# A written task order for one fused attention and local-transformer kernel, with weight splits in place and grouped score matmuls

## What was changed

The four streams, their rounds and the beam search go. The order of all 374 tasks is one written list of kinds, COURSE, in which the n-th mention of a kind is its n-th task; it may interleave tasks freely where the data allow it. The splits of the weights become tasks of that list (s_qkv twice, s_first, s_second, s_out, s_gate). Each weight now has a raw tile, which lies on the memory that its lo part takes: the lo part is written over the raw one, and no weight goes through a tile of another use. The loads that are needed later are issued in four portions, each behind the head copies of a pair of item 0 (p = 0 to 3). The durations in STEPS, from which `played` derives the banks, are other numbers. In a_st, the four or two precise matmuls of one head's bank follow each other, and the mask matmuls of both heads stand at the end of the group; their number and sizes stay as they were. Waits that only the shared staging tiles needed are gone.

```diff
-    "a_max": both([0.22, 0.18, 0.24]) + [("dve", us, (b // 2,), (), (b,)) for b, us in enumerate((0.74, 0.74, 0.52, 0.52, 0.62, 0.62))],
-    "a_neg": [("pe", 0.25, (), (0,), ()), ("act", 1.0, (0,), (), (0,))],
-    "a_st": both([0.97, 1.08, 0.54]) + [("act", us, (b // 2,), (), (b,)) for b, us in enumerate((0.72, 0.6, 0.6, 0.6, 0.4, 0.4))],
-    "a_pv": [("pe", 1.22, (), (0,), ()), ("dve", 0.65, (0,), (), (0,))],
-    "a_ot": [("pe", 0.46, (), (0,), ()), ("act", 0.74, (0,), (), ()), ("dve", 0.75, (1,), (), (0,))],
...
+              ("dve", 0.52, (1,), (), (3,)), ("dve", 0.65, (2,), (), (4,)), ("dve", 0.65, (2,), (), (5,))],
+    "a_neg": [("pe", 0.22, (), (0,), ()), ("act", 1.18, (0,), (), (0,))],
+    "a_st": [("pe", 1.03, (), (0, 1), ()), ("pe", 1.45, (), (2, 3), ()), ("pe", 0.66, (), (4, 5), ()),
+             ("act", 0.56, (0,), (), (0,)), ("act", 0.56, (0,), (), (1,)), ("act", 0.56, (1,), (), (2,)),
+             ("act", 0.56, (1,), (), (3,)), ("act", 0.35, (2,), (), (4,)), ("act", 0.35, (2,), (), (5,))],
+    "a_pv": [("pe", 1.27, (), (0,), ()), ("dve", 0.6, (0,), (), (0,))],
+    "a_ot": [("pe", 0.43, (), (0,), ()), ("act", 0.62, (0,), (), ()), ("dve", 0.67, (1,), (), (0,))],
...
+def played(order):
+
+    engines, slots, done, latest, taken_by = dict.fromkeys(HOP, 0.0), [0.0] * RING, {}, {}, []
+    for i, task in order:
+        steps = STEPS[task[0]]
...
-    for _ in range(sum(len(part) for part in STREAMS)):
-        found = []
-        for course in courses:
-            for side, n in enumerate(course.at):
...
+COURSE = """
+norm s_qkv f_first xt f_h s_first a_proj f_q f_v f_v f_v f_k a_max f_v a_v a_proj a_v f_qt f_q a_v a_neg a_v f_kt f_k
+a_st a_max f_qt f_q a_proj s_out a_pv a_neg f_kt f_k a_pv a_st a_max f_qt a_proj f_q a_ot a_neg f_kt f_k a_pv a_pv
+s_qkv a_st a_out f_qt a_max a_v f_kt a_v f_max a_ot a_pv a_pv f_max f_neg a_proj f_st f_neg f_max f_pv f_pv a_out f_st
+f_neg f_max f_ot f_pv f_pv s_gate f_st f_neg a_ot a_neg f_ot f_pv f_pv f_st norm a_out a_st f_ot f_pv f_pv f_first
+a_max f_ot f_h a_proj f_wo f_q f_v f_v f_k f_mean a_neg a_pv a_pv a_max f_var f_qt f_q a_st f_kt f_k f_v a_v a_proj
...
+f_st f_neg a_v out f_ot f_pv f_pv f_st a_out a_neg f_ot f_pv f_pv a_pv f_ot a_max a_ot f_wo a_st a_out f_mean a_neg
+a_pv a_pv f_var a_st f_rep a_ot a_pv a_pv f_gate a_out f_up f_up f_up a_ot f_down a_out out
+"""
...
+def read_course():
+
+    turns = {kind: iter(turns_of(kind)) for kind in STEPS}
+    return [next(turns[kind]) for kind in COURSE.split()]
+
+
+TAKEN = played(read_course())
...
 PLACE = {event: k for k, event in enumerate(ORDER)}
-assert len(PLACE) == len(ORDER) == sum(len(part) for part in STREAMS)
+assert len(PLACE) == len(ORDER) == sum(len(turns_of(kind)) for kind in STEPS)
...
     return {
-        "a_proj": lambda: [(i, ("xt",), 99)] + [(j, task, 2) for j, task, _ in pair_before(i, "a_st", at[0] - 2)],
-        "a_v": lambda: [(i, ("xt",), 99)] + pair_before(i, "a_pv", 2 * at[0] - 3, 1),
-        "a_out": lambda: [(i, ("a_ot", *at), 99)] + ([(i - 1, ("out",), 0)] if at[0] == PAIRS - 1 else []),
+        "a_proj": lambda: [(i, ("xt",), 99), (0, ("s_qkv", at[0] // 4), 99)] + [(j, task, 2) for j, task, _ in pair_before(i, "a_st", at[0] - 2)],
+        "a_v": lambda: [(i, ("xt",), 99), (0, ("s_qkv", at[0] // 2), 99)] + pair_before(i, "a_pv", 2 * at[0] - 3, 1),
...
 
-        Wqkv = [sb(f"Wqkv_{s}", [P, 3 * HEADS * HEAD], F32R) for s in ("hi", "lo")]
-        Wout = [sb(f"Wout_{s}", [P, PAIRS, DIM], F32R) for s in ("hi", "lo")]
-        Lqkv = [[sb(f"Lqkv{l}_{s}", [P, 3 * INNER], F32R) for s in ("hi", "lo")] for l in range(DEPTH)]
+        def split_weights(name, columns):
+
+            high = sb(f"{name}_hi", [P, columns], F32R)
+            with nc.sbuf_tensor(f"{name}_raw", [P, columns], F32) as raw:
+                pass
+            return high, sb(f"{name}_lo", [P, columns], F32R), raw
+
+        *Wqkv, Wqkv_raw = split_weights("Wqkv", 3 * HEADS * HEAD)
+        *Wout_flat, Wout_raw = split_weights("Wout", PAIRS * DIM)
+        Wout = [part[:, :].rearrange("p (c n) -> p c n", n=DIM) for part in Wout_flat]
+        Lqkv, Lqkv_raw = zip(*((parts, raw) for *parts, raw in (split_weights(f"Lqkv{l}", 3 * INNER) for l in range(DEPTH))))
         Lwo = sb("Lwo", [P, LPAIRS, DIM])
...
 
-        staging = [probs[0][:, 0:2 * SEQ], probs[1][:, 0:2 * SEQ], lprobs[0][:, :], lprobs[1][:, :]]
-        wqkv_pieces = [part[:, k * SEQ:(k + 1) * SEQ] for part in staging for k in range(part.shape[1] // SEQ)]
-        staged_Lqkv = ff[:, :, :].rearrange("p c n -> p (c n)")
-        staged_Lw1 = staged_Lqkv[:, 0:DEPTH * 2 * HID]
...
+        weights_in, weights_hi, weights_lo = (
+            [sem(f"{name}_{part}") for name in ("Wqkv", "Lqkv0", "Lqkv1", "Wout", "Lw1")] for part in ("in", "hi", "lo"))
+        pieces_in = [sem(f"Wqkv_piece{k}") for k in range(6)]
 
         HALF = [slice(j * HEAD, (j + 1) * HEAD) for j in range(2)]
         OTHER = HALF[::-1]
         heads = lambda ap: ap.rearrange("p (h d) -> p h d", d=HEAD)
         tiles_of = lambda ap: ap.rearrange("p (t n) -> p t n", t=TILES)
 
-        def weight_pieces(event):
-
-            if event == (0, ("f_h", 0)):
-                return whole_qkv[0], 0, [([w[:, k * SEQ:(k + 1) * SEQ] for w in Lqkv[0]], staged_Lqkv[:, k * SEQ:(k + 1) * SEQ])
-                                         for k in range(3)]
-            if event == (0, ("a_ot", 0)):
-                return staged_out, OUT_WEIGHTS, [
-                    ([w[:, 4 * k:4 * (k + 1), :].rearrange("p c n -> p (c n)") for w in Wout], staged_Wout[k])
-                    for k in range(2)]
-            if event == (0, ("f_v", 0, TILES - 1)):
-                return whole_qkv[1], 1, [
-                    ([w[:, k * SEQ:(k + 1) * SEQ] for w in Lqkv[1]], staged_Lqkv[:, k * SEQ:(k + 1) * SEQ]) for k in range(3)]
-            if event == (0, ("f_st", 0, 0)):
-                return staged_gates, GATE_WEIGHTS, [
-                    ([w[:, :] for w in Lw1[l]], staged_Lw1[:, l * 2 * HID:(l + 1) * 2 * HID]) for l in range(DEPTH)]
-            return None, None, []
+        def weight_pieces(task):
+
+
+            def thirds(pair, raw, pieces=range(3)):
+                return [[part[:, k * SEQ:(k + 1) * SEQ] for part in (*pair, raw)] for k in pieces]
+
+            return {"s_qkv": lambda: (0, thirds(Wqkv, Wqkv_raw, SPLIT_ORDER[3 * task[-1]:3 * task[-1] + 3])),
+                    "s_first": lambda: (1, thirds(Lqkv[0], Lqkv_raw[0])),
+                    "s_second": lambda: (2, thirds(Lqkv[1], Lqkv_raw[1])),
+                    "s_out": lambda: (3, thirds(Wout_flat, Wout_raw, range(2))),
+                    "s_gate": lambda: (4, [[part[:, :] for part in (*Lw1[l], Lw1_raw[l])] for l in range(DEPTH)])}[task[0]]()
...
+                    sp.dma_start(Wqkv_raw[:, k * SEQ:(k + 1) * SEQ], W_qkv[:, k * SEQ:(k + 1) * SEQ]).then_inc(pieces_in[k], 16)
 
             load(x_res[:, :, :], slice(0, 1), x_loaded)
             sp.dma_start(vecs[:, :], vectors[:, :]).then_inc(params, 16)
             projection_weights(SPLIT_ORDER[:3])
-            sp.dma_start(staged_Lqkv, wqkv[0]).then_inc(whole_qkv[0], 16)
             sp.dma_start(const_tables[:, 0:LAST_TABLES_A], tables_of[:, 0:LAST_TABLES_A].bitcast(BF16)).then_inc(masks_a_in, 16)
+            sp.dma_start(Lqkv_raw[0][:, :], wqkv[0]).then_inc(weights_in[1], 16)
             turn_tables(0)
             sp.dma_start(yT[:, :], head_scales.broadcast_to([P, DEPTH * 4 * HEAD])).then_inc(scales_in, 16)
-            projection_weights(SPLIT_ORDER[3:])
-
-            def later_weights():
-                sp.dma_start(const_tables[:, LAST_TABLES_A:], tables_of[:, LAST_TABLES_A:].bitcast(BF16)).then_inc(masks_f_in, 16)
-                for k in range(2):
-                    sp.dma_start(staged_Wout[k], W_out[:, k * SEQ:(k + 1) * SEQ]).then_inc(staged_out, 16)
-                output_weights(0)
-                down_weights(0)
+
+            def later_weights(p):
+                if p == 0:
+                    for k in range(2):
+                        sp.dma_start(Wout_raw[:, k * SEQ:(k + 1) * SEQ], W_out[:, k * SEQ:(k + 1) * SEQ]).then_inc(weights_in[3], 16)
+                elif p == 1:
+                    projection_weights(SPLIT_ORDER[3:])
+                    sp.dma_start(const_tables[:, LAST_TABLES_A:], tables_of[:, LAST_TABLES_A:].bitcast(BF16)).then_inc(masks_f_in, 16)
+                    sp.dma_start(Lqkv_raw[1][:, :], wqkv[1]).then_inc(weights_in[2], 16)
+                elif p == 2:
+                    for l in range(DEPTH):
+                        sp.dma_start(Lw1_raw[l][:, :], w1[l]).then_inc(weights_in[4], 16)
+                elif p == 3:
+                    output_weights(0)
+                    for l in range(DEPTH):
+                        down_weights(l)
...
                 place((upper, slice(0, 2)), slice(0, 4, 3))
+                if i == 0:
+                    later_weights(p)
 
...
```

(93 more changed lines are left out.)

191 lines of the change are left out of this document (91 added, 100 removed).

## The program it belongs to

```python
def _layernorm(x, axis=-1, eps=1e-05):
    m = jnp.mean(x, axis=axis, keepdims=True)
    v = jnp.var(x, axis=axis, keepdims=True)
    return (x - m) / jnp.sqrt(v + eps)
...
# L0_attn_x: (16, 512, 128) f32, attention 16 heads of 64; local transformer DEPTH 2, 8 heads of 64, WINDOW 64
qkv = x @ W_qkv + b_qkv
Q, K, V = ...
scores = jnp.einsum('bqhi,bkhi->bhqk', Q, K) / jnp.sqrt(jnp.float32(HEAD_SIZE))
mask = jnp.triu(jnp.full((S, S), -10000.0, dtype=scores.dtype), k=1)
probs = jax.nn.softmax(scores + mask, axis=-1)
vals = jnp.einsum('bkhi,bhqk->bqhi', V, probs)
return vals @ W_out + b_out
...
def _layer(x, wqkv, qs, ksc, wo, lg, lb, w1, b1, w2, b2):
    h = shift_token(x)
    q, k, v = jnp.split(h @ wqkv, 3, axis=-1)
    q = l2norm(q) * qs
    k = l2norm(k) * ksc
    q, k = rotary_xpos(q, k)
    o = local_attention(q, k, v)        # causal, a window of 64
    x = x + o @ wo
    h = layernorm(shift_token(x)) * lg + lb
    a, g = jnp.split(h @ w1 + b1, 2, axis=-1)
    return x + (a * jax.nn.gelu(g, approximate=False)) @ w2 + b2
...
xn = _layernorm(x, axis=-1)
x = x + _L0_attn_ref(xn, ...) + _L0_ffn_ref(xn, ...)     # _L0_ffn_ref applies _layer twice
```

## The kernel as it stood

| | before |
| --- | --- |
| time, median of 3 runs | 440.8 us (438.38 to 442.23) |
| the profiled execution | 440.65 us, span of its slowest core 438.9 us |
| spans of the 8 cores | 430.6 to 438.9 us |
| TensorE (PE) busy | 367.9 us, 84% |
| PE weight loads (PEld) busy | 271.4 us, 62% |
| VectorE (DVE) busy | 301.8 us, 69% |
| ScalarE (ACT) busy | 226.4 us, 52% |
| GpSimd (POOL) busy | 133.8 us, 30% |
| mean granted TensorE clock of that core | 0.946 of full speed |
| DMA | 38.43 MB, 88 GB/s on average |

### One profiled run, no edit

One profiled execution on the slowest core, in us unless ns is written; L12 is line 12 of the kernel. 1 busy time (PEld: TensorE's weight loads), 2 busy tenths in 40 slices (PEclk: granted clock), 3 DMA queues, 4 the chain that ended last, 5 costly groups with the idle time before them and its releaser, 6 DMA issues.

```text
span 438.9 us, 10761 instructions; the slowest of 8 cores (430.6 to 438.9 us)
## 1 busy us (share of the span) xinstructions
PE 367.9 (84%) x4096; PEld 271.4 (62%) x4096; DVE 301.8 (69%) x948; ACT 226.4 (52%) x395; POOL 133.8 (30%) x143
## 2 busy tenths in 40 slices
PE   1618788788998999899988998698988889999894
PEld 1416566557764777567756776476666657776572
DVE  2835498937847898794966997557397787593634
ACT  2615556545464646746437666453645663645350
POOL 6120366700000688400009584000077830000000
PEclk9985999958999999999998999999996999999998
DMA  7992460836006060942400609160060081340600
GB/s 218 268 222 57 101 144 2 193 101 135 13 9 139 1 147 0 202 102 54 95 25 11 134 1 199 31 146 2 13 134 1 16 185 33 97 100 5 142 0 24
DMA packets 14450, 38.43 MB, mean 88 GB/s; under 512 B 2240, under 2 KB 2624, under 8 KB 14144
## 3 DMA queue, kind: packets, MB, share of 16 engines
q1 hardware_dynamic: 14400, 37.75, 37.6%
HBM read 8.32 MB, written 0.52 MB: 20 GB/s over the span
## 4 chain that ended last, share of the span: by engine, by line
PE 44%; DVE 22%; POOL 12%; DMA 8%; issue 7%; ACT 5%; SPq 2%; POOLq 0%; DVEq 0%; ACTq 0%
DMA stacked<-of_pair 7%; PE bank L1375 6%; POOL rnorm L857 6%; DVE bank L1128 5%; PE bank L1376 4%; PE bank L1282 4%; PE bank L1404 3%; PE bank L1466 3%; PE bank L1275 3%; PE bank L1392 3%; PE bank L1419 3%; PE bank L1276 3%; PE bank L1277 3%; DVE scratch L1184 2%; PE bank L1504 2%
## 5 line engine op out<-in xcount | busy, mean ns | idle before, releaser
L1375 PE MATMUL bank<-stacked 128*128 128x512 f32 (+3 forms) x128 | 55.5, 435 | 13.4 <-DMA stacked<-of_pair 12.7
L855 POOL TENSOR_SCALAR ssc<-ss 128x8 f32<-128x8 f32 x32 | 12.8, 399 | 164.8 <-DVE ss L1191 163.6
L1128 DVE CUSTOM_DVE_ANT_0 bank<-bank,const_tables 128x128 f32<-128x128 f32 (+3 forms) x128 | 58.4, 530 | 5.5 <-PE bank L1327 5.4
L953 ACT ACTIVATE probs<-bank 128x512 f32<-128x512 f32 (+1 forms) x96 | 44.3, 534 | 22.8 <-PE bank L1377 21.5
L857 POOL TENSOR_TENSOR rnorm<-ssc,minus_half 128x8 f32<-128x8 f32 x32 | 53.6, 1675 | 2.7
L1145 DVE CUSTOM_DVE_ANT_0 bank<-bank,const_tables 128x192 f32<-128x192 f32 x128 | 41.4, 398 | 8.7 <-PE bank L1346 8.4
L1376 PE MATMUL bank<-stacked 128*128 128x512 f32 (+3 forms) x128 | 45.2, 353 | 0.0
L1404 PE MATMUL bank<-Va,probs 128*64 128x65 f32 x1280 | 43.2, 225 | 1.6 <-ACT stacked L940 1.0
L1404 PEld LDWEIGHTS bank<-Va,probs 128*64 128x64 f32 x1280 | 40.2, 139 | 6.0 <-issue 5.5
L1108 DVE SCALAR_TENSOR_TENSOR of_pair<-bank,vecs,of_pair 128x512 fp32r<-128x512 f32 x32 | 22.7, 746 | 27.3 <-ACT of_pair L915 27.0
L994 ACT ACTIVATE scratch<-bank 128x512 f32<-128x512 f32 x32 | 19.1, 598 | 40.9 <-DVE ss L1191 31.8
(11 more groups left out here) (156 smaller groups left out, 946.0 us busy)
## 6 DMA issues: line engine op xcount, KB each, us to landing
stacked<-of_pair SPq DMA_DIRECT2D x96, 256.0 KB, 5.2
V_shifted<-Vf SPq DMA_DIRECT2D x4, 520.0 KB, 6.3
V_shifted<-Vf SPq DMA_DIRECT2D x4, 390.0 KB, 7.6
ff<-in_wqkv SPq DMA_DIRECT2D x2, 768.0 KB, 8.7
x_res<-in_x SPq DMA_DIRECT2D x4, 256.0 KB, 5.1
probs<-in_W_qkv SPq DMA_DIRECT2D x4, 256.0 KB, 6.8
rope_t<-in_rope SPq DMA_DIRECT2D x2, 512.0 KB, 7.6
ff<-in_w SPq DMA_DIRECT2D x2, 341.0 KB, 8.0
```

Source lines behind the costliest of these rows:

```text
L953: psum.raise_read(a.activation(probs[j][:, at:at + n], psum.bank(i, task, (u, j))[:, 0:n], ACT.Exp, scale=float(HEAD) ** -0.5), i, task, ( ...
L1128: ins = v.tensor_tensor_reduce(psum.bank(i, task, (u, j))[:, at:at + n], psum.bank(i, task, (u, j))[:, at:at + n], future[:, SEQ - n:SEQ], ...
L1375: mm(bank[j][:, at:end], K_hi_lo[:, j, tile(k)], Q_hi_twice[:, j, queries], start=True, stop=False)
```

## Expected

TensorE was taken to bound the kernel, busy for 367.9 of 438.9 us. Start 9 us, middle 9 us and a_st 3 us sum to 21 us off 440.8, so 420 us, range 404 to 437 us.

## Timing with the edit

Run time went down by 4.7%.

The changed kernel takes 420.1 us (median of 4 runs, 418.59 to 420.41), against 440.2 us of the kernel before. The ratio is 0.953, with a 95% interval of 0.949 to 0.957. The prediction was 420 us.

What follows compares the result with a forecast made beforehand.

Steps and rivals of the forecast that it cites:

- the start: First a_st's wait for Q and K copies: moving about 1.7 MB of weights behind them, with other work, takes 9 us off.
- the scores: TensorE's matmuls in a_st: grouping takes five of eight entries behind a mask away in each of 16 tasks, 3 us.
- the middle: From 100 to 400 us TensorE idles some 30 us; the new order fills a third, 9 us.
- many small waits, just what an order over all tasks can fill: TensorE's idle time from 100 to 400 us, some 30 us, consists of many small waits that reordering can partly fill.
- The strongest way to the other side: Middle: DVE, ACT and POOL chains miss the written order, TensorE's idle time grows 15 us, ending at 444 us; slower 0.06.
- what neighbouring masks lose: In a_st, a loss from masks standing side by side, taken off the grouping's gain of up to 0.07 us per entry.

## Review

### Why the prediction was right in its sum, and where it was wrong

The time was predicted at 420 us and measured at 420.1 us. This hit is luck in part: of three terms one held (the start, 9 us), one was half of what was measured (the scores, 3 us against 6), and one hardly existed (the middle, 9 us against 2). The shorter end of the kernel, 2 us, was not forecast. The figures of idle and busy time here are means of the eight cores of one profiled execution, where nothing else is said.

**The cause of the 20 us.** Two things that were measured apart make it. First, TensorE's score matmuls became shorter by grouping: without it the changed kernel took 427.3 us, 1.6% more by the ratios, and with it alone the kernel before took 434.6 us, 1.5% less. Second, TensorE waits less: with the grouping in place, the new task order, the later weight loads and the splits in place together take the ratio from 0.986 to 0.953, some 14 us, and TensorE's idle time from 70.9 to 57.8 us, 9.4 us of that in the first 100 us. Putting the old order back alone gave 429.1 us, putting three loads back ahead of the copies of Q and K alone gave 430.4 us, and keeping the new order for only the first 91 of 374 tasks gave 421.8 us. So order and loads are both needed; splits in place and the new bank durations were not tested apart.

**The start, predicted at 9 us: right, in size and mechanism.** The reasoning was that the copies of Q and K stand behind some 1.7 MB of weights in SyncE's queue, worth 6 us of transfer, and that other work and a better clock give the rest. TensorE's idle time in the first 100 us fell from 33.0 to 24.0 us. With the old order and the moved loads it was 28.1 us, and with the new order and the loads back in front of the copies 31.1 us. So the loads are worth 5 to 7 us of it and the order 2 to 4, each the more with the other in place. The last of the first pair's copies landed at 33.4 us with the loads in front and at 25.5 us without, and in the old order at 31.7 and 25.8 us: 6 to 8 us, near the 6 us of the estimate. With the loads in front the late copies also held ScalarE up (10.4 us in one wait, 1.7 us with the loads moved, on the slowest cores), and with it the evictions that TensorE needs. By the Trainium skill (DMA: Bandwidth & Descriptors, Queues, rings and completion order) each DMA engine takes the descriptors of a queue in ring order; these landings agree.

**The order, 9 us beside the new loads.** Against the old order under the same loads, TensorE's idle time is 9.0 us less at the same busy time: 4.2 us in the first 100 us, 3.8 from 100 to 400 us and 1.0 behind. Keeping only its first 91 tasks shortens the mean span by 6.8 of 8.7 us.

**The middle, predicted at 9 us: wrong.** From 100 to 400 us TensorE was idle 29.6 us before and 27.6 after, 2 us less (on the slowest cores 28.5 and 29.4). The step that failed was "many small waits, just what an order over all tasks can fill". It did fill them: on the slowest cores the waits for neg, kn, qn and const_tables fell from 19.3 to 2.0 us in the whole span. But the idle time came back in a few long pieces: waits of over 3 us each, none in this stretch before, made up 15.4 of the 27.6 us. The reordering set tasks of the attention where the head copies had not been made. ScalarE's wait for the copies over the whole span, before, after, and with the old order behind the 91st task:

```profile
ACT of_pair L915 <- DMA stacked<-of_pair: 15.2, 3, 9.9
```

```profile
ACT of_pair L869 <- DMA stacked<-of_pair: 37.6, 8, 8.2
```

```profile
ACT of_pair L867 <- DMA stacked<-of_pair: 20.2, 5, 7.5
```

With the old order in that part TensorE had no wait of over 3 us there, was idle 31.5 us, and the kernel took 421.8 us, the same within its interval; the written middle's 4 us less of idle time went with a granted clock of 0.940 instead of 0.966 and 1.7 us more of busy time. The strongest way to the other side, that chains of other engines grow TensorE's idle time in the middle by half, was thus half true: they ate most of the gain that was forecast there, and took nothing from elsewhere. Whether the written durations are what misled the order is not shown.

**The scores, predicted at 3 us: right mechanism, half the size.** The step that was mis-sized is the loss taken off. The prediction priced a precise matmul behind a mask matmul at "up to 0.07 us" more, five times a task, which is 5.6 us in 16 tasks, and took off nearly half as "what neighbouring masks lose". By the timelines at full clock a 512-column one took 0.31 us after a mask and 0.23 us after another precise matmul, so the price was right. But the two masks of a head pair took 0.09 us side by side, the same as two apart at 0.04 to 0.05, so there was no loss to take off. The short uses gained as much: the 128-column matmul has 0.15 us behind a mask and 0.06 us behind the 384-column product of the same head. The median task fell from 3.58 to 3.20 us, and 16 tasks make 6.1 us; the two runs on the grouping measured 6.4 and 6.6 us.

The extra cost behind a mask fits a weight load that begins late. At full clock the loads for the precise matmuls took 0.19 to 0.20 us each. In a row of precise matmuls the load for the next begins as the one before it starts, and 0.19 us of load fit under the 0.23 us of a 512-column matmul. Behind a mask, which gives only 0.04 us of cover, the load for the next precise matmul begins 0.08 us later than that (127.24 us where the matmul before it started at 127.16), and the next matmul starts 0.04 to 0.05 us behind its load's end in both kernels:

```profile
127.24 0.19 PEld L1376 LDWEIGHTS bank<-stacked 128*128 128x128 f32 x1
```

```profile
99.30 0.19 PEld L1306 LDWEIGHTS bank<-stacked 128*128 128x128 f32 x1
```

The Trainium skill (TensorE: Matmul & The Clock Gate, LDWEIGHTS) puts a load at its columns divided by 1.2, so 107 ns for 128. The bf16 loads of the mask come near it (105 ns in the mean, 96 ns at full clock), those of the fp32r operands don't, and here the measured 0.19 us decides. That the late load is the whole of the cost was read from the timelines and not tested apart.

**What was not forecast.** The end of the kernel got 2 us shorter. And on the slowest cores TensorE's busy time fell by 10.1 us (367.9 to 357.9), where the grouping gave 6 to 7 us of time. Most of that surplus is a matter of which core is compared: in the mean of the eight cores it fell by 4.7 us (362.7 to 358.0). Grouping alone took 4.8 us off the busy time of the kernel before, and ungrouping added 6.1 us to that of the changed kernel. Busy time contains stretches at a low clock, and the mean granted clock fell from 0.960 to 0.940 by the whole change, so busy time isn't the same as time won.

### To carry to other kernels

A wait for a copy at the start has two parts, what stands before it in the queue and what the other engines can do until it lands; here each part alone was worth about 1% and both together 3.3%. That the sum is more than its parts is within the noise of the times (1.1%) and seen in the idle time of the profiles, so judge them together as well as apart. When small waits of the bounding engine are filled by a new order, look next at the engines that walk the same list: one of them that waits for a DMA gives the idle time back in longer pieces (15.2 us of ScalarE's waits for copies became 37.6). Short matmuls of another type or other weights between long ones should be put together: here it took no matmul away and gave 1.5%.

### What the hardware showed that was not expected

The granted clock went with the spread of the idle time rather than with its sum. The mean granted clock of three of the eight cores, in the full change (all eight: 0.933 to 0.946) and with the old order behind the 91st task (0.957 to 0.972):

```profile
core 1: 418.6 us, clock 0.942
core 3: 417.6 us, clock 0.944
core 5: 412.8 us, clock 0.933
```

```profile
core 4: 420.0 us, clock 0.957
core 5: 415.7 us, clock 0.972
core 7: 417.9 us, clock 0.970
```

The written middle has less idle time in TensorE (27.6 against 31.5 us from 100 to 400 us, mean of eight cores) and yet a lower clock there (0.95 against 0.98), and both kernels end within half a per cent. The clock falls where the long waits are. Between 100 and 400 us the eight cores of the full change have 46 stretches at the low level, each of them beside one of TensorE's 49 waits of over 2 us. With the old order behind the 91st task there were 15 such waits and 18 stretches, and before 19 and 15, where some stretches stand beside shorter waits. The windows of after show one:

```profile
180.00:200.00 20.00, 19.90 (x287) 14.77 (x284) 17.59 (x69) 11.11 (x18) 0.00 (x0) 1.00 0.05 13
200.00:220.00 20.00, 14.20 (x145) 10.84 (x144) 12.24 (x36) 8.19 (x16) 7.64 (x8) 0.83 0.37 82
```

From 200 to 220 us TensorE waited 3.9 us at once for of_pair, was busy 14.2 us, and had 0.83 of its clock, a mix of its two levels of 1.2 and 2.4 GHz; in the 20 us before, with 0.1 us of idle time, it had all of it. So a long wait costs its own length and, mostly, some matmuls at half speed behind it. That short waits of the same sum cost less is what the two kernels suggest; no run changed the spread alone. The Trainium skill (TensorE: Matmul & The Clock Gate, Part 1: The HAM clock gate) says that the default state is throttled and activity releases the throttle; these windows agree.
